# The last period of a fused eight-batch attention kernel: another order of its stages

### What is the reference?

```python
# first layer, 20 heads of 64
x = cross_attention(layer_norm(x, g1, be1), layer_norm(x, g1, be1), ...) + x    # "self"
x = cross_attention(layer_norm(x, g2, be2), context, ...) + x                   # "cross"
x = geglu_ff(layer_norm(x, g3, be3), ...) + x                                   # "ff0".."ff4", "y2"
# second layer, 8 heads of 20, on hidden_states = x
hs = _mha(hidden_states @ Wq, enc @ Wk, enc @ Wv)                # "enc": 252 context rows as keys
ca_q1 = jnp.einsum('btc,th->bch', ca, Wq_ca)                     # from the last 4 context rows
ca_hs1 = _mha(ca_q1[:, indices, :], residual, residual)          # "ca": x as keys and values
ca_hs2 = _mha(ca_hs1 @ Wq, ca @ Wk_ca, ca @ Wv_ca)               # "cq2","s2","p2T","c2T","c2w"
out = (hs + ca_hs2) @ Wout + b_out + residual                    # "final"
```

### What does the change do?

Only the table of the last period changes. Its stages before were: cross 6, ca 5, self 7, enc 5, ca 6, cross 7, enc 6, six slots without heads, ca 7, enc 7, five slots without heads. After the change they are: cross 6, self 7, ca 5, enc 5, cross 7, ca 6, enc 6, three slots without heads, ca 7, enc 7, five slots without heads. The fills and small steps are the same, dealt anew over the slots.

```diff
 LAST = [
     ("cross", -1, ["v2_3-1 v2_4-1 low2-2 pt+0", "q2_2-1 ff0-2", "k2_2-1 ff1-2", "q2_3-1 ff2-2", "k2_3-1 ff3-2", "q2_4-1 ff4-2",
-                   "k2_4-1 final-3", "keyT-2 v2p-2", "blocks-2 y2-2", "qk0+0 x3T-2"]),
-    ("ca", -2, ["q2T-2 v0+0", "qk1+0 v1+0 sum2-1 outres-2", "ctx+0 v2+0 var2-1", "cq1T-1 v3+0 rows2-1"]),
-    ("self", 0, ["ln2T-1 qk2+0 res2-1", "qk3+0 v4+0 low2-1", "qk4+0 ff0-1", "qk5+0 ff1-1", "qk6+0 ff2-1", "qk7+0 ff3-1", "qk8+0 ff4-1",
-                 "qk9+0 cq2-2", "v2_0+0 s2-2", "v2_1+0 y2-1 s2exp-2"]),
-    ("enc", -2, ["k2_0+0 x3T-1 s2norm-2", "p2T-2 v2_2+0 sum1+0", "c2T-2 v2_3+0 var1+0", "c2w-2 v2_4+0 rows1+0"]),
-    ("ca", -1, ["ln1T+0 k2_1+0 res1+0", "- blocks-1 low1+0", "q2_0+0 final-2", "q2_1+0 cq1T+0"]),
-    ("cross", 0, ["v2p-1 q2T-1 outres-1", "q2_2+0 keyT-1", "k2_2+0 cq2-1", "q2_3+0 s2-1", "k2_3+0 - s2exp-1", "q2_4+0 - s2norm-1",
-                  "k2_4+0 p2T-1", "- c2T-1", "blocks+0 c2w-1", "- -"]),
-    ("enc", -1, ["- -", "- - sum2+0", "- - var2+0 late2+0", "ln2T+0 - res2+0"]),
-    ("none", 0, ["ff0+0 ff1+0", "ff2+0 final-1", "ff3+0 ff4+0", "keyT+0 -", "v2p+0 y2+0", "x3T+0 - outres+0"]),
-    ("ca", 0, ["q2T+0 -", "- -", "- -", "- -"]),
-    ("enc", 0, ["- -", "- -", "- cq2+0", "- s2+0"]),
+                   "k2_4-1 final-3", "qk0+0 keyT-2", "qk1+0 y2-2", "v0+0 x3T-2"]),
+    ("self", 0, ["qk2+0 v2p-2", "qk3+0 v1+0 outres-2 sum2-1 var2-1", "qk4+0 blocks-2 rows2-1", "qk5+0 ln2T-1 res2-1", "qk6+0 v2+0 low2-1",
+                 "qk7+0 v3+0", "qk8+0 ff0-1", "qk9+0 ff1-1", "v4+0 ff2-1", "ctx+0 ff3-1"]),
+    ("ca", -2, ["q2T-2 ff4-1", "k2_0+0 v2_0+0 sum1+0 var1+0", "k2_1+0 v2_1+0 rows1+0 pt+0", "ln1T+0 - res1+0 pt+0"]),
+    ("enc", -2, ["v2_2+0 v2_3+0 low1+0", "q2_0+0 y2-1", "x3T-1 cq2-2", "q2_1+0 s2-2"]),
+    ("cross", 0, ["v2_4+0 keyT-1 s2exp-2", "q2_2+0 v2p-1 s2norm-2", "k2_2+0 p2T-2", "q2_3+0 c2T-2", "k2_3+0 c2w-2", "q2_4+0 q2T-1",
+                  "k2_4+0 final-2", "blocks-1 cq1T-1", "- - outres-1", "- -"]),
+    ("ca", -1, ["- -", "- - sum2+0 var2+0", "- - rows2+0 pt+0", "ln2T+0 cq1T+0 res2+0"]),
+    ("enc", -1, ["ff0+0 ff1+0", "ff2+0 cq2-1", "ff3+0 ff4+0", "s2-1 keyT+0 s2exp-1"]),
+    ("none", 0, ["- - s2norm-1", "p2T-1 y2+0", "c2T-1 x3T+0"]),
+    ("ca", 0, ["q2T+0 c2w-1", "v2p+0 -", "blocks+0 -", "final-1 -"]),
+    ("enc", 0, ["- -", "- - outres+0", "- cq2+0", "- s2+0"]),
     ("none", 0, ["- - s2exp+0 s2norm+0", "p2T+0 -", "c2T+0 -", "c2w+0 -", "- final+0"]),
 ]
```

### What does the profiler show before the change?

How to read it: one execution, slowest core, us unless ns; L and a number is a source line. 1 busy time by engine, 2 the same in 40 slices (tenths; PEclk the granted TensorE clock), 3 DMA queues, 4 the chain that set the end, 5 groups by cost and what they waited for, 6 DMA issues and landing times.

```text
span 1146.9 us, 26106 instructions
## 1 busy us (share of the span) xinstructions
PE 1093.5 (95%) x9264; PEld 884.8 (77%) x9264; DVE 719.6 (63%) x1870; ACT 813.4 (71%) x2593; POOL 509.0 (44%) x585
## 2 busy tenths in 40 slices
PE   5999999999999999999999999999999999999778
PEld 4877888887788878887778877887778878777556
DVE  7777666666655566656676566756666476555532
ACT  6768777776577777867777677876778567777544
POOL 2344444444344454534454444544445354444432
PEclk9999999999799999999999999999999999999875
DMA  9310000000000000000000000000000000000000
GB/s 246 91 41 2 1 5 1 1 2 7 4 2 7 8 1 5 1 7 7 2 5 1 13 1 5 1 6 9 2 5 1 7 2 2 1 7 1 1 6 7
DMA packets 13558, 15.15 MB, mean 13 GB/s; under 512 B 3252, under 2 KB 11192, under 8 KB 13432
## 3 DMA queue, kind: packets, MB, share of 16 engines
q1 hardware_dynamic: 12776, 11.19, 3.7%
q10 hardware_dynamic: 656, 2.31, 0.6%
HBM read 12.18 MB, written 1.31 MB: 12 GB/s over the span
## 4 chain that ended last, share of the span: by engine, by line
PE 76%; ACT 11%; DVE 7%; issue 5%; DMA 1%; POOL 0%; SPq 0%; ACTq 0%; DVEq 0%
PE o_bank L1091 14%; PE s_bank L1048 13%; PE t_bank L1063 13%; PE pa L1001 9%; PE y_bank L1109 6%; ACT prob L549 6%; PE pb L1001 5%; PE pa L1009 3%; ACT pT L563 3%; DVE nmax L724 2%; PE pb L1177 2%; PE pb L1009 2%; PE pa L1189 1%; ACT qk_hi L575 1%; DVE qk_lo L793 1%
## 5 line engine op out<-in xcount | busy, mean ns | idle before, releaser
L462 POOL TENSOR_TENSOR prob<-prob,rinv 128x512 f32<-128x512 f32 (+2 forms) x448 | 429.8, 980 | 592.3 <-DVE rinv L732 592.3
L549 ACT ACTIVATE prob<-s_bank,nmax 128x256 f32<-128x256 f32 (+2 forms) x832 | 382.5, 471 | 254.7 <-DVE nmax L724 220.6
L724 DVE TENSOR_REDUCE nmax<-s_bank 128x2 f32<-128x512 f32 (+1 forms) x384 | 246.5, 684 | 149.7 <-PE s_bank L1048 148.8
L563 ACT ACTIVATE pT<-t_bank 128x512 f32<-128x512 f32 (+1 forms) x448 | 228.8, 572 | 31.7 <-PE t_bank L1063 30.6
L1063 PE MATMUL t_bank<-ident,prob 128*128 128x128 f32 (+2 forms) x1664 | 225.5, 278 | 0.0
L1063 PEld LDWEIGHTS t_bank<-ident,prob 128*128 128x128 f32 (+2 forms) x1664 | 193.1, 145 | 9.3 <-issue 6.0
L1091 PE MATMUL o_bank<-pT,val_buf 128*64 128x256 f32 x1280 | 173.4, 392 | 12.2 <-ACT pT L563 12.0
L549 ACT ACTIVATION_READ_ACCUMULATOR prob<-s_bank,nmax 128x1 f32 (+1 forms) x832 | 168.5, 203 | 0.0
L732 DVE RECIPROCAL rinv<-rsum 128x2 f32<-128x2 f32 (+1 forms) x448 | 70.2, 161 | 104.7 <-ACT prob L549 101.8
L793 DVE TENSOR_TENSOR qk_lo<-pa,qk_hi 128x512 fp32r<-128x512 f32 x143 | 98.8, 691 | 55.3 <-ACT qk_hi L575 55.3
L1091 PEld LDWEIGHTS o_bank<-pT,val_buf 128*64 128x64 f32 x1280 | 77.6, 136 | 63.9 <-ACT pT L563 23.9
(11 more groups left out here) (235 smaller groups left out, 1906.7 us busy)
## 6 DMA issues: line engine op xcount, KB each, us to landing
wo<-in_w_o SPq DMA_DIRECT2D x2, 800.0 KB, 14.7
xs<-in_x SPq DMA_DIRECT2D x8, 160.0 KB, 2.3
second_buf<-in_w_main ACTq DMA_DIRECT2D x2, 640.0 KB, 4.2
out<-o_sb SPq DMA_DIRECT2D x8, 160.0 KB, 1.9
second_buf<-in_w_ctx SPq DMA_DIRECT2D x1, 960.0 KB, 14.0
second_buf<-in_w_rem ACTq DMA_DIRECT2D x2, 480.0 KB, 5.3
ctx_in<-in_ctx SPq DMA_DIRECT2D x8, 96.0 KB, 2.1
wf<-in_w_f SPq DMA_DIRECT2D x1, 400.0 KB
```

The costliest lines, as they stand in the source:

```text
L462: pool.tensor_tensor(p, p, r, ALU.mult).then_inc(sems["norm_ready"], 1)
L549: last = act.activation(prob[0:min(q, P), i % RING, t * k:t * k + k], s_bank[i % 2][0:min(q, P), t * TOK:t * TOK + k], ACT.Exp, bias=nmax[ ...
L563: act.activation(pT[:, i % RINGT, :, 0:q], src, ACT.Copy).then_inc(sems["pT_ready"], 1)
L724: dve.tensor_reduce(nmax[:, i % RINGT, :], s_bank[i % 2][:, :].rearrange("p (t k) -> p t k", t=2)[:, :, 0:k], AX.X, ALU.max, negate=True). ...
```

### How fast was the old version?

| what | value |
|---|---|
| time, median of 3 runs | 1145.59 us (1140.07 to 1152.88) |
| the profiled execution's own time | 1149.12 us |
| its span | 1146.9 us |
| PE busy | 1093.5 us, 95% |
| PE weight loads busy | 884.8 us, 77% |
| ACT busy | 813.4 us, 71% |
| DVE busy | 719.6 us, 63% |
| POOL busy | 509.0 us, 44% |
| mean granted clock of TensorE | 0.97 |

### Did it help?

The kernel needs nearly the same time, 0.46% less.

| | before | after |
|---|---|---|
| median, 16 runs each | 1146.94 us (1140.07 to 1152.88) | 1143.9 us (1135.13 to 1146.38) |
| ratio to before | 1 | 0.9954, 95% interval 0.9932 to 0.9976 |
| profiled execution / its span | 1149.12 / 1146.9 us | 1144.41 / 1142.5 us |
| PE busy | 1093.5 us | 1094.7 us |
| mean granted clock | 0.97 | 0.972 |

The new order is faster by 0.46% by the ratio, some 5 us; the two medians are 3.0 us apart. The forecast was 1134 us, 11 us faster, in a range up to 1143. The 16 runs after the change lie in two groups: seven between 1135.1 and 1140.7 us at a mean granted clock of 0.976 to 0.983, nine between 1143.5 and 1146.4 us at 0.970 to 0.973; the profile shown here is one of the second group.

A forecast was written before the change was run, and what follows sets the result against it. PE was taken to bound up to cross 7's end, then batch 7's chain of layer norm, feed-forward and second layer; 14.20 less 1.2, plus 4.4, less 4.4, less 2 gave 11 us, so 1134 us, range 1123 to 1143.

The forecast's parts named there:

- That TensorE bounds the kernel up to the end of cross 7: Up to near 1059 us TensorE (PE) bounds: busy 23.31 of 25.60 us around ca 5, 13.34 of 14.20 in ca 6.
- That cross 7 ends 13 us sooner, because the 14.20 us of ca 6 go behind it: End of batch 7's cross attention: ca 6's 14.20 us move behind it, less 1.2, so it ends near 1046 us.
- That the first feed-forward product follows the end of cross 7 in 16 us in place of 20.4: Batch 7's layer norm: its steps run one slot sooner under short slots, gaining 4.4 us; feed-forward starts near 1062 us.
- That the stretch from there to y2 takes 20 us: Batch 7's first feed-forward product to y2: 15.6 us becomes 20, shared with enc 6 (11.11 us of PE); y2 near 1082.
- strongest way to a slower kernel: PE at low clock under bare ca 6 and enc 6, plus waits at junctions: near 1150 us; slower by over 1% 0.07.
- That the rest behind y2 grows by 2 us: From y2 to the end: 51.7 us keep their length, but take in moved steps of batch 6, adding 2 us.
- The rival that the clock alone took the gain: From a follow-up, no chance given: with idle gaps filled, the new order is 9 to 11 us faster than the old.

### Why was the prediction right in its direction and wrong in its size?

The main cause of the small gain: two terms of the sum were mis-sized. Cross attention of batch 7 (cross 7) ends 7.0 us sooner where 13 were forecast, because half of the 13.9 us that left with the stage ca 6 came back, above all in cross 7, which grew by 3.9 us, and in enc 5, by 2.3. And the stretch from batch 7's first feed-forward product to y2, the product that closes its feed-forward, grew by 13.0 us where 4.4 were forecast, from 15.6 to 28.6 us, because the slots of enc 6 now stand between the feed-forward products and TensorE ran an estimated two thirds of the stretch at half clock (mean 0.67). So the feed-forward starts 11.8 us sooner and y2 1.2 us later. The last stretch, from y2 to the last matmul, gave 3.8 us back, at a clock of 0.82 against 0.62. That leaves 2.6 us of gain in the two profiles where 11 were forecast: 6.0 of the missing 8.4 us lie ahead of the end of cross 7, and 2.4 behind it, where the overshoot of one stretch and the shorter tail nearly cancel.

**That TensorE bounds the kernel up to the end of cross 7:** it held. In the new order TensorE is busy in 44.78 of the 46.10 us of cross 7. One of the rows for it was misread, at no cost to the sum: the window of 25.60 us with TensorE busy for 23.31 is not ca 5 alone, whose slots take 16.8 us there, but also some 9 us of self 7.

**That cross 7 ends 13 us sooner, because the 14.20 us of ca 6 go behind it:** the place was right and the size wrong, and this is the step that cost most of the gain; it ended 7.0 us sooner. Ca 6 went away with 13.9 us, but cross 7 grew by 3.9 us (42.2 to 46.1) and enc 5 by 2.3 (20.0 to 22.3), ca 5 by 0.4, and cross 6 and self 7 together by 0.4. A stage's length held fills as well as its heads: the projections for cross 7 that stood in ca 6 had to be done in another place ahead of cross 7, and the fills v2_4, final and cq1T came into cross 7 itself, against cq2 and s2 that left it. The stage ahead of cross 7 is now enc 5, whose last transposes and values run in the first slots of cross 7: 16 value products of 256 columns in place of ca 6's 16 of 96. TensorE's busy time in cross 7 grew by 3.0 of the 3.9 us (41.75 to 44.74). The growth of cross 7 is not the clock's, which was 1.00 in either order, and it stayed (46.0 us) with TensorE's idle time filled by useless matmuls; which of the moved pieces makes it up was not tested by a run. The growth of enc 5 goes with the clock: it ran at 0.77 against 0.91 before, and with the idle time of TensorE filled in ca 5 and enc 5, and y2 one slot up, enc 5 took 18.9 us at 1.00. But filling ca 5 and enc 5 alone, at 0.92, brought the end of cross 7 forward by only 0.6 us (192.7 to 192.1 from the first scores of cross 6), as ca 5 grew by 1.2 us.

**That the first feed-forward product follows the end of cross 7 in 16 us in place of 20.4:** from the last scores it took 18.6 us in place of 23.4, 4.8 us less where 4.4 was forecast. This step was right.

**That the stretch from there to y2 takes 20 us:** taken by itself this step missed by most; it took 28.6. Up to 1078 us the chain runs on PE alone, the same eight score products of enc 6 take 1.98 us there and 1.10 us a little later, and neighbouring feed-forward products start 0.21 us apart and later 0.12. With useless matmuls in the idle gaps from ca 6 on, the clock was 1.00 from cross 7 to y2 and the stretch took 22.8 us with 27 of these matmuls in it; with useless matmuls only in ca 5 and enc 5 ahead of it, it took 23.4 us at 0.87. So by these two stretches at least 5 to 6 of the 8.6 us of overshoot go with the half clock, a term that the sum had left at nothing, and at most some 3 us are the order's own. The 20 us were reached only with y2 moved one slot up as well, 19.5 us at 0.91, and that puts work of enc 6 behind y2. The price of enc 6 was also read from a window that doesn't hold it: the 11.11 us of TensorE's work included the last values of cross 7 and not the values of enc 6, which follow with 1.94 and 1.07 us. The prediction had seen the half clock as its strongest way to a slower kernel, "PE falls to the low clock already under the bare ca 6 and enc 6", and had left it out of the sum; the low clock came, but the kernel didn't become slower. The Trainium skill says of the clock, on its page "TensorE: Matmul & The Clock Gate", in Part 1: "the default state is throttled, and activity releases the throttle." The traces agree: with more matmuls in the same slots the clock of the two stretches from cross 7 to y2 was 1.00 and 1.00, against 0.87 and 0.67, one profile each.

**That the rest behind y2 grows by 2 us:** it shrank by 3.8 us in the profile, 48.1 to 44.3, at a higher clock. It isn't a fixed tail. Where y2 alone was moved up, its start came 3.6 us closer to the first feed-forward product and the stretch behind it grew by 3.2 us; the ratio to the kernel before stayed at 0.9954 (0.9918 to 0.9989). In that profile TensorE's remaining work of enc 6 was only put off. Why the clock of the last stretch was higher in the new order was not tested.

**The rival that the clock alone took the gain** doesn't hold. With useless matmuls in TensorE's idle time, the old order took 0.9966 of the kernel before and the new one 0.9928: still some 4 us apart, as without them. These intervals overlap, but single executions with the same mean clock of 0.985 are as far apart, 1140.97 to 1141.98 us against 1137.61 and 1137.68; and in the profiles of these two kernels y2 started 236.1 us behind the first scores of cross 6 in the old order, with the clock at 1.00 from cross 7 to y2, and 234.4 us in the new one, at 1.00 and 0.93 in the two stretches. The old order loses to the clock as well, most of it in its last stretch: 51.7 us at 0.62, against 47.5 at 0.78 with useless matmuls ahead of it. Part of the forecast was never there, above all the 3.9 us by which cross 7 grew. What remains open is how much of the whole time each part is worth: with y2 one slot sooner and the gaps filled the kernel took 1134.09 us, 0.9916 of the kernel before, but its interval overlaps that of the bare change, every stretch above is read from one profile of each kernel, and no run separates the three added "pt" marks, which move copies behind a slot's exponentials, from the order.

**The range**, 1123 to 1143 us, missed the median of 1143.9 by 0.9 us.

### What carries over to other kernels?

When a stage is moved under another one's latency, subtract only what really leaves: list the fills that have to stay ahead, and add them to the stages that take them, together with the transposes and values that a stage leaves in the slots behind it. Then price the place it goes to at the clock that the trace shows there (here 0.67 in the partly idle slots from 1072 to 1082 us of the kernel before); a chain that was short because little shared its slots, 15.6 us here, grew to 28.6 when a whole stage did. And compare the starts of milestones (last scores, first product, y2, last matmul) in both traces: they show a gain of 11.8 us lost again 28 us later, which the total of 0.46% hides.

### What did the runs show of the hardware?

TensorE fell to half clock after short waits. In the kernel after, ahead of the fall under ca 6, the longest waits that the trace shows on PE were 0.30 and 1.87 us; from 1062 to 1066 us the granted clock was 0.50 with PE busy all the time, and the neighbouring products that follow start 0.21 us apart until about 1078 us, against 0.12 later. Matmuls that only add work made no kernel slower: 77 of them, with y2 one slot sooner, went with a median of 1134.09 us, where the same order without them took 1139.61 us beside the same runs of the kernel before; the ratios are 0.9916 (0.9873 to 0.9959) and 0.9954 (0.9918 to 0.9989), so that they help is likely and not settled.
